# A transformer block on one core: where the first heads are split, how the first weights and inverses are made, and when the second keys are split

**Profile.** How to read it: one execution, slowest core, us unless ns; L and a number is a source line. 1 busy time by engine, 2 the same in 40 slices (tenths; PEclk the granted TensorE clock), 3 DMA queues, 4 the chain that set the end, 5 groups by cost and what they waited for, 6 DMA issues and landing times. The chain is left out here.

```text
span 2064.2 us, 45015 instructions
## 1 busy us (share of the span) xinstructions
PE 1827.6 (89%) x15380; PEld 916.2 (44%) x15380; DVE 1686.1 (82%) x1790; ACT 1384.3 (67%) x2537; POOL 605.6 (29%) x369
## 2 busy tenths in 40 slices
PE   7945999999999999999999999999996725999990
PEld 4522333333333333333333333333334724999990
DVE  6778799999979999997999999999943733777774
ACT  1320588888878888886888888888892313666650
POOL 1058011161151233124115114121033034344326
PEclk9975699999989999997999999999998656999995
DMA  5747001310130041031014004001005025677745
GB/s 192 235 97 200 8 23 43 47 39 23 46 63 23 23 64 43 22 54 34 23 41 66 23 23 84 22 22 34 27 9 176 2 87 170 216 231 224 224 156 168
DMA packets 120352, 170.68 MB, mean 83 GB/s; under 512 B 33840, under 2 KB 80976, under 8 KB 118608
## 3 DMA queue, kind: packets, MB, share of 16 engines
q1 hardware_dynamic: 106464, 145.17, 26.1%
q10 hardware_dynamic: 10608, 14.42, 2.0%
q0 software_dynamic: 3072, 8.39, 1.3%
HBM read 113.12 MB, written 37.50 MB: 73 GB/s over the span
## 5 line engine op out<-in xcount | busy, mean ns | idle before, releaser
L1010 DVE TENSOR_REDUCE att_mx<-att_PM 128x2 f32<-128x1024 f32 x1024 | 1247.3, 1225 | 101.2 <-PE att_PM L887 95.8
L978 ACT ACTIVATE att_probs<-att_PS 128x512 f32<-128x512 f32 x2048 | 1111.4, 596 | 202.8 <-PE att_PS L874 100.5
L920 PE MATMUL att_PV<-att_probs,att_VU 128*32 128x256 f32 x8192 | 668.0, 398 | 10.2 <-ACT keep_sums L999 6.2
L874 PE MATMUL att_PS<-att_QE,K 50*128 50x512 f32 x2048 | 541.1, 505 | 8.0 <-issue 5.9
L887 PE MATMUL att_PM<-K,QM 50*128 50x512 f32 x2048 | 440.1, 419 | 47.7 <-DVEq L1019 32.5
L874 PEld LDWEIGHTS att_PS<-att_QE,K 50*128 50x128 f32 x2048 | 205.3, 186 | 450.6 <-ACT att_probs L978 430.2
L920 PEld LDWEIGHTS att_PV<-att_probs,att_VU 128*32 128x32 f32 x8192 | 163.8, 108 | 378.9 <-issue 212.7
L798 POOL CAST att_mh<-att_m 128x16 fp32r<-128x16 f32 x32 | 6.5, 204 | 905.6 <-DVE att_m L1017 905.4
L887 PEld LDWEIGHTS att_PM<-K,QM 50*128 50x128 f32 x2048 | 204.8, 194 | 71.4 <-DVE att_mx L1010 37.5
L551 POOL TENSOR_TENSOR QM<-QS,QM 16x1024 fp32r<-16x1024 f32 x64 | 153.3, 2395 | 126.7 <-ACT QM L280 118.6
L542 POOL TENSOR_TENSOR K<-KS,K 16x4096 fp32r<-16x4096 f32 x14 | 124.8, 8916 | 1.8 <-POOL K L825 1.3
(11 more groups left out here) (181 smaller groups left out, 1865.1 us busy)
## 6 DMA issues: line engine op xcount, KB each, us to landing
ffn_w<-in_w SPq DMA_DIRECT2D x46, 1024.0 KB, 5.4
att_QE<-QM SPq DMA_DIRECT2D x32, 512.0 KB, 3.0
QS<-qkT SPq DMA_DIRECT2D x192, 64.0 KB, 2.3
KS<-qkT SPq DMA_DIRECT2D x42, 256.0 KB, 8.9
qkT<-KS ACTq DMA_DIRECT2D x16, 512.0 KB, 4.0
routed_rows<-att_zero SPq DMA_DIRECT2D x23, 256.0 KB, 4.0
ffn_rows<-routed_rows SPq DMA_DIRECT2D x23, 256.0 KB, 3.3
expert_rows<-ffn_y ACTq DMA_DIRECT2D x23, 256.0 KB, 4.9
```

The lines of the kernel that those rows point to most:

```text
L874: nc.tensor.matmul(PS[score_bank(i)][:], K[r % BODY // CHUNKS][rows, ab, kt * P:(kt + 1) * P], QE[r % 2][rows, ab, :], start=True, stop=Tr ...
L920: last = nc.tensor.matmul(PV[32 * h:32 * h + VW, cols], VU[r // CHUNKS % 2][:, j, h, :], probs[:, j % SLOTS, h, cols], start=j == 0 and ha ...
L978: nc.scalar.activation(probs[:, kt % SLOTS, h, :], PS[score_bank(i)][:], ACT.Exp).then_inc(exps, 1)
L1010: nc.vector.reduce_max(mx[:, r % 2, at:at + 2, kc], PM[bank][:], AX).then_inc(maxima, 1)
```

**Old kernel.**

- time, median of 3: 2060.65 us (2053.67 to 2065.51)
- profiled execution: 2066.0 us, span 2064.2 us
- PE busy: 1827.6 us (89%)
- DVE busy: 1686.1 us (82%)
- ACT busy: 1384.3 us (67%)
- POOL busy: 605.6 us (29%)

**Computes.**

```python
mod = (_silu(c) @ wmod).reshape(2, 6, 1, 256)
sa, ca, ga, sb, cb, gb = (mod[:, 0], mod[:, 1], mod[:, 2], mod[:, 3], mod[:, 4], mod[:, 5])
ga = (2 * (ga >= 0) - 1) * jnp.maximum(jnp.abs(ga), 0.25)
gb = (2 * (gb >= 0) - 1) * jnp.maximum(jnp.abs(gb), 0.25)
h = _layernorm(x) * (1 + ca) + sa
# attention: qkv = h @ qkv_w.T + qkv_b, rope on q and k,
# softmax(q k.T * 16**-0.5) v, then @ proj_w.T + proj_b
x = x + ga * attention(h)
h = _layernorm(x) * (1 + cb) + sb
# ffn: the expert of the highest gate logit, relu(h w1 + b1) w2 + b2
x = x + gb * ffn(h)
```

**Change tried.**

- The low parts of the first queries and keys are made by VectorE, between the rotations of chunks 6 and 7, instead of by GpSimd. Their load is issued one pass earlier in SyncE's loop (pass 4 in place of 5), and ScalarE makes the high parts after chunk 4's store in place of chunk 6's.
- The column means of the weights are products of the unscaled weights with `ones` scaled by the modulation (`spread`), so the weights need not be scaled first; scaling and centring are then one VectorE instruction. The means of the second sequence's weights, with the value biases, are made behind chunk 0 and not ahead of it. The factor of the queries goes into ScalarE's copy.
- The inverses of the first 512 tokens are spread over the partitions by a product of `ones` with a diagonal matrix, without the way through DRAM.
- The stage's end no longer waits for the stores to `qkT`; GpSimd and SyncE wait for them in the next stage, ahead of the setting and loading of `KS`.
- GpSimd splits the second unit's keys behind the first shifts and the third queries.
- Some counters that only mark waits are made once for the kernel.

```diff
...
+        spread = sb("spread", [P, KD, B, P])
+        diagonal = cb[:].rearrange("p k b n -> p (k b) n")
...
             load_tokens(0)
+            sp.dma_start(cols[:], g.qkv_b).then_inc(s_cols, 16)
             load_tables(0)
             load_tokens(1)
+            store_row(0)
+            load_row(1)
             load_tables(1)
-            sp.dma_start(cols[:], g.qkv_b).then_inc(s_cols, 16)
-            store_row(0)
-            load_row(0)
-            load_row(1)
             load_x(2)
             load_x(3)
             for q in range(ROUND):
+                if q == CHUNKS:
+                    for i in range(2):
+                        sp.wait_ge(stored[i], STORES * CHUNKS // 2)
+                    sp.wait_ge(set_up, 4)
+                    load_keys(sp, g, first_keys, 0)
+                    load_queries(sp, g, 0, 0)
...
-                if q == CHUNKS + 1:
-                    for i in range(2):
-                        sp.wait_ge(stored[i], STORES * CHUNKS // 2)
-                    sp.wait_ge(set_up, 4)
-                    load_keys(sp, g, first_keys, 0)
-                    load_queries(sp, g, 0, 0)
-            for i in range(2):
-                sp.wait_ge(stored[i], STORES * ROUND // 2)
             sp.wait_ge(g.queries_in, 96)
             sp.wait_ge(g.keys_in, 96)
...
-            pool.wait_ge(high_queries, 1)
-            low_queries(nc, pool, g.QM[0], g.QS, split, 0)
-            pool.wait_ge(high_keys, 1)
-            low_keys(nc, pool, g.K[0], first_keys, split, 2)
...
...
-                if q == CHUNKS + 2:
+                if q == CHUNKS:
...
-            def scale_weights(b):
+            def spread_scale(b):
                 for k in range(KD):
-                    one = scale[:, k, b:b + 1]
-                    nc.vector.tensor_scalar(wf[b][:, k, 0:D], wq[:, k, 0:D], one, SCALE, ALU.mult, ALU.mult)
-                    last = nc.vector.tensor_scalar_mul(wf[b][:, k, D:QKV], wq[:, k, D:QKV], one)
-                last.then_inc(weights_scaled, 1)
-            def centre_weights(b, n):
+                    last = nc.vector.tensor_scalar_mul(spread[:, k, b, :], ones[:], scale[:, k, b:b + 1])
+                last.then_inc(spread_set, 1)
+            def make_weights(b, n):
                 dve.wait_ge(x_products, n)
-                dve.wait_ge(weights_scaled, b + 1)
                 mean = psx[:].rearrange("p a n -> p (a n)")[:, 0:QKV]
                 for k in range(KD):
-                    last = nc.vector.tensor_sub(wf[b][:, k, :], wf[b][:, k, :], mean)
+                    last = nc.vector.scalar_tensor_tensor(wf[b][:, k, :], wq[:, k, :], scale[:, k, b:b + 1], mean,
+                                                          ALU.mult, ALU.subtract)
                 last.then_inc(weights_ready, 1)
+            def widen(dst, column):
+                for k in range(KD):
+                    for b in range(B):
+                        last = nc.vector.tensor_copy(dst[:, k, b, :], column(k, b).to_broadcast([P, P]))
+                last.then_inc(cb_set, 1)
+            def first_row():
+                dve.wait_ge(inverses, 1)
+                dve.wait_ge(set_up, 2)
+                for t in range(CH // P):
+                    last = nc.vector.tensor_scalar(diagonal[:, t, :], g.ident[:], g.rs[:, t:t + 1], float(D),
+                                                   ALU.mult, ALU.mult)
+                last.then_inc(diagonal_set, 1)
             statistics(0, 0, 8)
             dve.wait_ge(x_products, 1)
@@ -347,35 +354,35 @@
             nc.vector.tensor_scalar_add(scale[:], psx[:, 1, 384 + KD * B:384 + 2 * KD * B].rearrange("p (k b) -> p k b", b=B),
                                         1.0).then_inc(x_taken, 1)
             dve.wait_ge(x_taken, 1)
-            dve.wait_ge(s_wq, 16)
-            scale_weights(0)
+            dve.wait_ge(set_up, 3)
+            spread_scale(0)
             statistics(0, 8, 16)
             aggregate(0)
             invert(0)
-            centre_weights(0, 2)
-            scale_weights(1)
+            first_row()
+            dve.wait_ge(s_wq, 16)
+            make_weights(0, 2)
+            dve.wait_ge(xT_in[0], 16)
+            dve.wait_ge(spread_row, 1)
+            nc.vector.tensor_mul(xT[0][:], xT[0][:], psq[:, 1, 1, :].unsqueeze(1).to_broadcast([P, KD, CH])
+                                 ).then_inc(tokens_scaled, 1)
...
+            spread_scale(1)
             def scale_tokens(q):
                 dve.wait_ge(xT_in[q % 2], 16 * (q // 2 + 1))
-                dve.wait_ge(R_in[q % 2], 16 * (q // 2 + 1))
+                dve.wait_ge(R_in[q % 2], 16 * ((q + 1) // 2))
                 nc.vector.tensor_mul(xT[q % 2][:], xT[q % 2][:], R[q % 2].unsqueeze(1).to_broadcast([P, KD, CH])
                                      ).then_inc(tokens_scaled, 1)
-            scale_tokens(0)
             scale_tokens(1)
-            statistics(1, 0, 8)
+            widen(cb, lambda k, b: cs[:, 0, k * B + b:k * B + b + 1])
...
                 if q == 0:
+                    dve.wait_ge(v_bias_products, 1)
+                    make_weights(1, 3)
+                    for b in range(B):
+                        last = nc.vector.tensor_add(bias_v[:, :, b], psx[:, 1, 416:416 + 2 * B].rearrange("p (n b) -> p n b", b=B)[:, :, b], cols[:, 4:6])
+                    last.then_inc(v_bias_taken, 1)
+                if q + 2 < ROUND:
+                    scale_tokens(q + 2)
+                if q == 0:
+                    statistics(1, 0, 8)
+                if q == 1:
                     statistics(1, 8, 16)
                     aggregate(1)
-                    centre_weights(1, 4)
-                if q == 1:
                     invert(1)
-                if q + 2 < ROUND:
-                    scale_tokens(q + 2)
+                if q == 2:
+                    dve.wait_ge(v_bias_taken, 1)
+                    widen(bvb, lambda k, b: bias_v[:, k, b:b + 1])
+                if q == 6:
+                    dve.wait_ge(high_queries, 1)
+                    dve.wait_ge(high_keys, 1)
+                    for hh in range(2):
+                        rows = slice(64 * hh, 64 * hh + HD)
+                        nc.vector.tensor_tensor(g.QM[0][rows, :, :], g.QS[rows, :, :],
+                                                g.QM[0][rows, :, :].bitcast(F32), ALU.subtract).then_inc(split, 1)
+                        rows = slice(64 * hh + 32, 64 * hh + 32 + HD)
+                        nc.vector.tensor_tensor(g.K[0][rows, :, :], first_keys[rows, :, :],
+                                                g.K[0][rows, :, :].bitcast(F32), ALU.subtract).then_inc(split, 1)
                 if q == 7:
-                    dve.wait_ge(x_products, 7)
+                    dve.wait_ge(x_products, 6)
                     for b in range(B):
                         nc.vector.tensor_add(g.gated[:, b, :], psx[:, b, 0:D], pb[:])
         @block.tensor
         def _(pe):
             pe.wait_ge(s_wa, 16)
-            pe.wait_ge(cb_set, 1)
+            pe.wait_ge(cs_set, 1)
             csT = cs[:, 0, :].rearrange("p (k b) -> p k b", b=B)
             at = 384
             for j in range(2):
@@ -426,21 +452,19 @@
                     at += B
             last.then_inc(x_products, 1)
...
             def column_means(b):
-                pe.wait_ge(set_up, 3)
-                pe.wait_ge(weights_scaled, b + 1)
+                pe.wait_ge(spread_set, b + 1)
                 for n0, n1 in ((0, 512), (512, QKV)):
                     for k in range(KD):
-                        last = nc.tensor.matmul(psx[:].rearrange("p a n -> p (a n)")[:, n0:n1], ones[:],
-                                                wf[b][:, k, n0:n1], start=k == 0, stop=k == KD - 1)
+                        last = nc.tensor.matmul(psx[:].rearrange("p a n -> p (a n)")[:, n0:n1], spread[:, k, b, :],
+                                                wq[:, k, n0:n1], start=k == 0, stop=k == KD - 1)
...
             pe.wait_ge(x_taken, 1)
+            pe.wait_ge(s_wq, 16)
             column_means(0)
+            pe.wait_ge(set_up, 3)
+            pe.wait_ge(diagonal_set, 1)
+            nc.tensor.matmul(psq[:, 1, 1, :], ones[:], diagonal.rearrange("p t n -> p (t n)"), start=True, stop=True
+                             ).then_inc(spread_row, 1)
             inverse_row(0)
+            biases(0, 4, psv[:, 2, :], bias_products)
             pe.wait_ge(weights_ready, 1)
-            biases()
-            pe.wait_ge(bias_taken, 1)
-            column_means(1)
-            pe.wait_ge(rows_copied, 1)
             for q in range(ROUND):
                 if q == CHUNKS:
                     pe.wait_ge(weights_ready, 2)
-                chunk(q)
+                query_key_products(q)
+                if q == 0:
+                    pe.wait_ge(rows_copied, 1)
+                value_products(q)
+                if q == 0:
+                    column_means(1)
+                    biases(4, 6, psx[:, 1, 416:432], v_bias_products)
```

(98 more changed lines are left out.)

26 lines of the change are left out of this document (12 added, 14 removed).

**Predicted.** In the first 200 us, VectorE's rotation, slowed by GpSimd, was taken to set the last chunk's end. Terms 17 + 3 + 3 + 3 - 1 = 25 us off 2060.65 gave 2036 us, range 2026 to 2049.

**Outcome.** The kernel now needs 0.6% less time.

The changed kernel takes 2044.23 us (median of 19 runs, 2035.87 to 2055.03) against 2057.69 us (19 runs of the kernel before, 2047.71 to 2065.51; the 2060.65 above is the median of the first three of them): a ratio of 0.994, 95% interval 0.9924 to 0.9956, so 12 to 13 us less. That lies within the range of 2026 to 2049 us, and by the ratio the kernel is 0.6% faster, as forecast (the interval reaches down to 0.44%); the gain is half of the 25 us of the sum.

What follows compares the result with a forecast made beforehand.

Steps and rivals of the forecast that it cites:

- The main cause: Last chunk's end: VectorE's rotation, slowed by GpSimd's subtractions on K, ends at 136 instead of 153.0 us, 17 us sooner.
- The cost of the split on VectorE: Between the rotations of chunks 6 and 7: four subtractions estimated at 12 us, then chunk 7's rotation of some 7 us.
- The end of the stage: From last rotation to first attention pair: no more wait for the stores, about 3 of 5.2 us go.
- The first shifts: First attention step: GpSimd's key split no longer holds the shifts 3 us past the maxima; 3 us gained.
- The start: Chunk 0: second column means and inverses' DRAM trip leave its path; may start 7 us sooner, 3 remain.
- take back 1: Before chunk 6: the earlier key load, queued ahead of its tokens, and ScalarE's wait for it cost 1 us.
- The slow case: Subtractions no faster on VectorE, early load holding chunk 6 by 8 us, lower TensorE clock 10 us: 2072 us; slower chance 0.02.

**Why the forecast was right, and why the gain is half of its sum.**

**The main cause is shown: VectorE no longer waits for GpSimd.** Before, GpSimd's subtractions on the first keys (19.41 us) ran beside VectorE's last rotation, and single instructions of 1.2 us took 9.82 us. With everything else of the change kept and the split put back on GpSimd, the kernel took 2058.12 us, as much as the kernel before (2057.69), and the shift product came at 199.12 us, again as before (199.24). With the split on VectorE as the only edit to the kernel before, it took 2049.37 us, and the shift product came 6.5 us sooner; the whole change's 12.8 us are that and 5.7 us behind the last rotation, from the stores and the first shifts (below). These 5.7 us stood even with the split back on GpSimd: from the last rotation to the shift product there were 40.5 us in each of the six executions that have this part of the change, and 46.3 and 46.4 in the two that don't. But the last rotation then ended at 158.58 us, 5.6 us later than in the kernel before, and the two cancelled: begun earlier, at 109 us, GpSimd's subtractions hit chunk 5's rotation, and TensorE had to wait in turn. The Trainium skill, page "SBUF — State Buffer", section "Who interferes with whom", says that a VectorE instruction with two inputs in SBUF contends with a GpSimd instruction that reads SBUF. Its section "Summary: rules for kernel authors", also of the Trainium skill, adds that the second of the two to issue "fully blocks" until the first is through. The trace agrees: one rotation instruction lasted as long as one subtraction of GpSimd (9.82 us beside 19.41 us for two).

**The cost of the split on VectorE was right.** The four subtractions were put at 12 us by the 1.2 us of a 1024-column instruction; from 127.60 to 138.95 they took 11.35. The rotation behind them took 6.9 us where 7 were said.

**The end of the stage was right.** Of the 5.2 us from the last rotation to the first pair of attention, 3 were to go with the wait for the stores; 3.0 went. No run put this or the next part back by itself.

**The first shifts were right.** GpSimd's split of the second keys behind them instead of ahead was to give 3 us. From the first pair to the shift product 2.7 us went (41.1 to 38.4).

**The start was worth less than said.** Chunk 0 was to begin 7 us sooner, with 3 left behind it. In the profiled execution it began 6.8 us sooner, but its first products took 8.70 us at a mean granted clock of 0.82 (7.3 before, at 0.96), the second means took 2.74 us behind it, and chunk 1 began 2.05 us sooner. Five other executions with the new start began chunk 0 some 1.3 us later than this one, and chunk 1 at 41.2 to 42.8 us, where two with the old start had 41.5 and 42.1: by those, next to nothing of the 3 us is left at chunk 1.

**The step that failed: "take back 1".** The forecast had only 1 us of loss between the start and the end of chunk 6's rotation, which should have come at 114.6 us. It came at 127.7. The kernel before had it at 116.6, so this stretch lost 11.1 us where 2 were to be won. Two things were missed.

- ScalarE works in program order. It takes the square roots of the second sequence ahead of chunk 1's value copies, and the change moved the statistics that these need behind chunk 1's rotation. TensorE stood 4.11 us for the copies ahead of chunk 2's value products and then ran at a lower clock, 5.41 us for products that take 3.62. The forecast had read the moved statistics only as VectorE's own work. With the square roots one pass later, the wait was gone, the shift product came 2.6 us sooner in an execution that began 1.3 us late (4.9 us sooner between the two runs that had the keys' load moved as well), and the kernel took 2041.88 us, which the scatter doesn't tell from 2044.23.
- The early load of the first keys, 17.6 us from issue to ScalarE's cast, goes ahead of chunk 6's tokens. TensorE stood 6.2 us, and chunk 6's first products took 9.64 us instead of 7.03. The risk was named, but priced at 1 us. It is no plain loss, though: with load and casts at their old places chunk 6 was undisturbed, but the split then waited 12.1 us for the cast, and the kernel took 2048.90 us. With the keys behind the tokens, TensorE waited 5.4 us for ScalarE instead, and the time was 2046.62 us, not to be told from the changed kernel's. In each of the three places tried, the keys' load held up something. With the load behind the tokens ScalarE's cast stood where it was; a later cast with it was not tried.

So, in the profiled executions, the 25 us of the sum became 12.8 at the shift product: 7.1 in place of 19 up to the last rotation, and 5.7 behind it where 6 were said. The times give about the same, 13.5 us between the medians. That the measured time fell within the stated range is due to its upper end, 2049 us, 13 us above the sum: no term of the forecast stood for the wait behind the square roots. The slow case that the forecast named, 2072 us, doesn't follow from its parts either: its 19.41 us for the keys in place of 9.6, its 8 us in place of 1 and its 10 us for the clock, added to 2036, give about 2063.

What no run tells apart is the share of the new means and of the first inverses by a product at the start; they weren't tried one by one.

**What to carry to other kernels.**

Before work is moved to another engine, look at what runs beside it: GpSimd's subtractions on 16 partitions stretched VectorE's rotation from 6.9 to 28.4 us, about twice as much as the 11.35 us that VectorE needs to do them itself. When work is reordered on one engine, list what every other engine awaits in program order behind it; both stalls that ate half of this gain were waits of ScalarE or of a DMA queue that stood ahead of unrelated copies or loads. And a stall of TensorE costs more than its length: price the slower products behind it too.

**What the runs showed of the hardware.**

- VectorE's reductions from PSUM were not slowed by GpSimd: the 32 ahead of the first shifts took 36.29 us in the kernel before, where GpSimd split the second keys beside them (two subtractions, 17.74 us), and 36.29 us after, where it doesn't. Rotations with both inputs in SBUF took 9.8 us instead of 1.2 beside the same kind of subtraction.
- VectorE and GpSimd took turns, and the delay went mostly one way. Beside GpSimd's two subtractions on 16x4096 (19.41 us) two VectorE instructions took 9.82 us each, 8.6 more than alone; the two subtractions took only 1.7 us more than the 17.74 beside the reductions.
- Behind a wait of 4.1 us, and behind one of 6.2 us, TensorE ran at a mean granted clock of 0.69 and 0.74 over its next 5.5 and 9.7 us, after 38 us at 1.00 in between: 1.8 and 2.6 us more in products.
- Ahead of attention TensorE was idle for 11.4 us (32.6 in the kernel before). The clock then stayed at the lower level, 1.2 GHz (0.50 granted from 148 to 200 us, in both kernels), and how long the first scores still ran at it differed between executions: until 219.7 us in the changed kernel's, 241.1 in that of before, 234.4 with the square roots later, counted to the first eight products of probabilities and values in 0.64 us instead of 1.08. No edit explains it in a plain way, and it can outweigh a gain ahead of it. From the shift product to the 257th of those products there were 68.2 us in the changed kernel and 75.6 with the square roots later, so that the latter, 2.6 us ahead at the shift product, was 4.8 us behind there. It is one reason why single executions don't tell a change of a few us. Between the two profiled spans, 30 us apart, 16.5 us were there by that product; the other 14 came later.
